# A recommendation tower on one core: two more tables looked up by matmul, and the last gram moved in between a tile's layers

### What does this kernel compute?

```python
e = jnp.stack([tbl_0[ids[:, 0]], ..., tbl_25[ids[:, 25]]], axis=1)     # 512 x 26 x 128
combined = jnp.concatenate([dense[:, None, :], e], axis=1)             # 512 x 27 x 128
interactions = jnp.einsum('bfd,bgd->bfg', combined, combined)
iu, ju = jnp.triu_indices(27, k=1)
z = interactions[:, iu, ju]                                            # 512 x 351
h = jnp.concatenate([z, dense], axis=1)                                # 512 x 479
h = jnp.maximum(h @ W_top1 + b_top1, 0.0)                              # 479 -> 512
h = jnp.maximum(h @ W_top2 + b_top2, 0.0)                              # 512 -> 256
y = h @ W_top3                                                         # 256 -> 1
```

### Which lines change?

Two more of the 1000-row tables are looked up by matmul: twelve lookups, and 14 tables gathered by 56 indirect DMAs. The last two lookups are cut by samples: the first 256 samples (tiles 0 and 1) ahead of gram 0, the second 256 behind it, each set of 16 matmuls into `hid_ps`, between turns 6, 7 and 8 and ahead of gram 1; gram 2 waits for them. The turns are 4, 4, 4 and 2 blocks for each tile, six of them among the lookups. Gram 3 moves from behind layers 2 to between the second and the third chunk of layer 1 of tile 2; tile 3 then runs its layers in `hid_ps`, `turn_ps` and parts of `gram_ps`, without warm-up matmuls. The ids of the first two lookups arrive as two rows and are spread over the partitions by two matmuls, not by a broadcast DMA; ScalarE's function table is loaded by a first small activation. The zero fills of `feat` and `pairs` move on VectorE from ahead of the lookups to behind them. The first layer's weights are loaded in pieces behind the lookups 5 to 10, and the 24 warm-up matmul instructions behind gram 0 and as many behind gram 3 are gone.

```diff
-MATMUL_TABLES = [1, 8, 14, 17, 18, 19, 20, 21, 22, 23]
+MATMUL_TABLES = [1, 8, 14, 17, 18, 19, 20, 21, 22, 23, 24, 25]
...
-DVE_CHUNKS = [6, 6, 7, 6, 7, 6, 7, 6, 7, 6]
+DVE_CHUNKS = [6, 6, 7, 6, 7, 6, 7, 6, 7, 6, 7, 6]
...
-TURNS = ([(t, a, a + GROUP) for t in range(TILES - 1) for a in range(0, GATHERS, GROUP)]
-         + [(TILES - 1, 0, 4), (TILES - 1, 4, 8), (TILES - 1, 8, 12), (TILES - 1, 12, 15), (TILES - 1, 15, 16)])
+TURNS = [(0, 0, 4), (0, 4, 8), (0, 8, 12), (0, 12, 14), (1, 0, 4), (1, 4, 8), (1, 8, 12), (1, 12, 14), (2, 0, 4), (2, 4, 8), (2, 8, 12), (2, 12, 14), (3, 0, 4), (3, 4, 8), (3, 8, 12), (3, 12, 14)]
 TURNS_UP_TO = [sum(1 for turn in TURNS if turn[0] <= t) for t in range(TILES)]
-TURNED_BEHIND = [[], [], [0], [1], [2], [3], [4], [5], [], [6]]
-
-
-WARM_UPS = 12
+TURNED_BEHIND = [[], [], [0], [1], [], [2], [3], [], [4], [5], [], []]
+
+
+WARM_UPS = [2, 8]
...
+        spread_ps = [gram_ps[:, n * LANE // GRAM_BANKS:(n + 1) * LANE // GRAM_BANKS, :] for n in range(SPREAD)]
+
+
+        last_hid1_ps = [hid_ps[0][:, 0, :], hid_ps[1][:, 0, :], turn_ps[0][:, 0, :], turn_ps[1][:, 0, :]]
+        last_hid2_ps = [gram_ps[:, c * LANE // GRAM_BANKS:c * LANE // GRAM_BANKS + CHUNKS2, :] for c in range(CHUNKS2)]
+        last_y_ps = gram_ps[0:1, 2 * LANE // GRAM_BANKS:2 * LANE // GRAM_BANKS + 2, :]
...
+            sp.dma_start(first_ids_i[:, :], ids_rows[0:SPREAD, :]).then_inc(first_ids_in, 16)
             sp.dma_start(index[:, :, :], ids).then_inc(index_in, 16)
             for n in range(LOOKUPS):
                 if n >= RING:
                     sp.wait_ge(low_set, n - RING + 1)
                     sp.wait_ge(onehot_set_s, n - RING + 1)
-                sp.dma_start(ids_i[n % RING][:, :], ids_rows[n:n + 1, :].to_broadcast([P, BATCH])).then_inc(ids_in[n], 16)
+                if n >= SPREAD:
+                    sp.dma_start(ids_sb[n % RING].bitcast(i32)[:, :],
+                                 ids_rows[n:n + 1, :].to_broadcast([P, BATCH])).then_inc(ids_in[n], 16)
                 for h in range(2):
                     sp.dma_start(table_sb[n % RING][:, h * HALF:(h + 1) * HALF],
                                  padded[n, :, h * HALF:(h + 1) * HALF]).then_inc(table_in[h][n], 16)
-                if n == RING:
+                if n == RING + 1:
                     sp.dma_start(dense_rows[:, :], dense_t).then_inc(dense_in, 16)
+                if n == RING + 2:
                     sp.dma_start(dense_sb[:, :], dense_pair_columns).then_inc(small_in, 16)
-            sp.dma_start(w1_sb[:, :, :], w1).then_inc(w1_in, 16)
+            for s in range(SLOTS + 1):
+                sp.wait_ge(lookup_done, WHOLE - SLOTS + s)
+                sp.dma_start(w1_sb[:, s, :], w1[:, s, :]).then_inc(w1_in[s], 16)
...
+            def samples(n):
+                return BATCH if n < WHOLE else HALF_BATCH
+
+            def lookup_bank(n):
+                return lookup_ps[n % 2][:, 0:samples(n) // STEP, :]
+
             def look_up(n):
                 if n >= 2:
                     pe.wait_ge(lookup_out, n - 1)
@@ -212,10 +247,20 @@
                             pe.wait_ge(onehot_set_v, DVE_BEFORE[n] + c + 1)
                         elif part == 0:
                             pe.wait_ge(onehot_set_s, n + 1)
-                        last = nc.tensor.matmul(lookup_ps[n % 2], parts[n % 2][:, part, c * DIM:(c + 1) * DIM],
-                                                onehot[n % 2][:, c, :].rearrange("p (a b) -> p a b", b=STEP), start=(part == 0 and c == 0),
+                        last = nc.tensor.matmul(lookup_bank(n), parts[n % 2][:, part, c * DIM:(c + 1) * DIM],
+                                                onehot[n % 2][:, c, 0:samples(n)].rearrange("p (a b) -> p a b", b=STEP),
+                                                start=(part == 0 and c == 0),
                                                 stop=(part == PARTS - 1 and c == ROW_CHUNKS - 1))
                 last.then_inc(lookup_done, 1)
+
+            def look_up_rest(n):
+                for part in range(PARTS):
+                    for c in range(ROW_CHUNKS):
+                        last = nc.tensor.matmul(hid_ps[n % 2][:, :, :], parts[n % 2][:, part, c * DIM:(c + 1) * DIM],
+                                                onehot[n % 2][:, c, HALF_BATCH:].rearrange("p (a b) -> p a b", b=P),
+                                                start=(part == 0 and c == 0),
+                                                stop=(part == PARTS - 1 and c == ROW_CHUNKS - 1))
+                last.then_inc(rest_done, 1)
...
                     pe.wait_ge(lookup_out, LOOKUPS)
                     pe.wait_ge(dense_out, 1)
                     pe.wait_ge(rest_set, 1)
-                else:
+                elif t == 2:
+                    pe.wait_ge(rest_out, LOOKUPS - WHOLE)
+                if t >= 1:
                     pe.wait_ge(pairs_out_v, t)
                     pe.wait_ge(pairs_out_s, 2 * t)
...
+            def layer1(t, c):
+                if c >= 2:
+                    pe.wait_ge(hid1_out, CHUNKS1 * t + (c - 1))
+                elif t == 0:
+                    pe.wait_ge(rest_out, c + 1)
+                elif c == 1:
+                    pe.wait_ge(y_out, t)
+                else:
+                    pe.wait_ge(hid2_out, CHUNKS2 * t)
+                layer1_dense(t, c, hid1_ps[c])
+                if c == 0:
+                    pe.wait_ge(pairs_out_v, t + 1)
+                    pe.wait_ge(pairs_out_s, 2 * t + 2)
+                layer1_pairs(t, c, hid1_ps[c])
...
+            def last_layers(t):
+                pe.wait_ge(y_out, t)
+                for c in range(CHUNKS1):
+                    layer1_dense(t, c, last_hid1_ps[c])
+                pe.wait_ge(pairs_out_v, t + 1)
+                pe.wait_ge(pairs_out_s, 2 * t + 2)
+                for c in range(CHUNKS1):
+                    layer1_pairs(t, c, last_hid1_ps[c])
+                for k in range(CHUNKS1):
+                    pe.wait_ge(hid1_out, t * CHUNKS1 + (k + 1))
+                    for c in range(CHUNKS2):
+                        product = nc.tensor.matmul(last_hid2_ps[c], w2_sb[:, k, c * P:(c + 1) * P],
+                                                   hid1[:, k, :].rearrange("p (a b) -> p a b", b=STEP),
+                                                   start=(k == 0), stop=(k == CHUNKS1 - 1))
+                        if k == CHUNKS1 - 1:
+                            product.then_inc(hid2_done, 1)
+                for k in range(CHUNKS2):
+                    pe.wait_ge(hid2_out, t * CHUNKS2 + (k + 1))
+                    last = nc.tensor.matmul(last_y_ps, w3_sb[:, k:k + 1],
+                                            hid2[:, k, :].rearrange("p (a b) -> p a b", b=STEP),
+                                            start=(k == 0), stop=(k == CHUNKS2 - 1))
+                last.then_inc(y_done, 1)
+
             def keep_warm(count):
                 for _ in range(count):
                     nc.tensor.matmul(hid1_ps[1], ident[:, :], ident[:, :], start=True, stop=True)
 
             pe.wait_ge(ident_set, 2)
-            keep_warm(WARM_UPS)
-            for n in range(LOOKUPS):
+            keep_warm(WARM_UPS[0])
+            pe.wait_ge(pick_set, 1)
+            pe.wait_ge(first_ids_cast, 1)
+            for n in range(SPREAD):
+                nc.tensor.matmul(spread_ps[n], pick[:, n:n + 1].to_broadcast([SPREAD, P]),
+                                 first_ids[:, :].rearrange("p (a b) -> p a b", b=STEP),
+                                 start=True, stop=True).then_inc(spread_done, 1)
+            keep_warm(WARM_UPS[1])
+            for n in range(WHOLE):
                 look_up(n)
                 for k in TURNED_BEHIND[n]:
                     turn(k)
+            look_up(LOOKUPS - 2)
+            look_up(LOOKUPS - 1)
+            gram(0)
+            turn(6)
+            look_up_rest(LOOKUPS - 2)
             turn(7)
-            gram(0)
-            keep_warm(WARM_WAIT)
+            look_up_rest(LOOKUPS - 1)
             turn(8)
             gram(1)
-            pe.wait_ge(w1_in, 16)
+            for s in range(SLOTS + 1):
+                pe.wait_ge(w1_in[s], 16)
             pe.wait_ge(w2_in, 16)
             pe.wait_ge(small_in, 64)
             layers(0, 9, 10)
             turn(11)
             gram(2)
             layers(1, 12, 13)
-            layers(2, 14, 15)
-            turn(16)
+            layer1(2, 0)
+            layer1(2, 1)
+            turn(14)
+            turn(15)
             gram(3)
-            pe.wait_ge(y_out, TILES - 1)
-            keep_warm(WARM_WAIT)
-            layer1(3, None)
+            layer1(2, 2)
+            layer1(2, 3)
             for k in range(CHUNKS1):
-                last_layer2(3, k)
-            layer3(3)
+                layer2(2, k)
+            layer3(2)
+            last_layers(3)
...
-            nc.vector.memset(feat[:, :, FEATURES:LANE, :], 0.0).then_inc(rest_set, 1)
-            for n in range(2):
```

(100 more changed lines are left out.)

25 lines of the change are left out of this document (14 added, 11 removed).

### What does the profiler show before the change?

One profiled execution on the slowest core, in us unless ns is written; L12 is line 12 of the kernel. 1 busy time (PEld: TensorE's weight loads), 2 busy tenths in 40 slices (PEclk: granted clock), 3 DMA queues, 4 the chain that ended last, 5 costly groups with the idle time before them and its releaser, 6 DMA issues.

```text
span 126.5 us, 2695 instructions
## 1 busy us (share of the span) xinstructions
PE 110.9 (88%) x1080; PEld 98.8 (78%) x1080; DVE 66.3 (52%) x154; ACT 67.9 (54%) x157; POOL 72.8 (58%) x71
## 2 busy tenths in 40 slices
PE   4939999999990899999939998989999998966993
PEld 4927888788860778889929998689998987966991
DVE  5869899999999607410690292204920100292000
ACT  0399879899799007822660287314845222291222
POOL 3878888889878878878787878777750000000000
PEclk9995999999998569999996899999999999996799
DMA  3899999877999212112121212122210000000000
GB/s 59 270 360 384 341 380 238 261 241 251 218 432 342 65 44 53 48 44 65 49 61 43 67 41 62 41 66 53 57 51 12 5 0 0 5 0 0 0 0 1
DMA packets 7533, 14.90 MB, mean 118 GB/s; under 512 B 2145, under 2 KB 2145, under 8 KB 7394
## 3 DMA queue, kind: packets, MB, share of 16 engines
q1 hardware_dynamic: 5474, 10.55, 25.8%
q0 software_dynamic: 2048, 4.20, 12.1%
HBM read 14.74 MB, written 0.00 MB: 117 GB/s over the span
## 4 chain that ended last, share of the span: by engine, by line
PE 53%; POOL 21%; DVE 8%; issue 7%; DMA 7%; ACT 4%; DVEq 0%
POOL rows L194 21%; PE gram_ps L243 14%; PE hid_ps L255 14%; PE gram_ps L215 10%; DVE pairs L353 7%; DMA rows<-tbl,index 5%; PE hid_ps L278 5%; PE turn_ps L226 4%; PE hid_ps L250 3%; PE hid_ps L299 2%; ACT pairs L353 2%; DMA index<-ids 1%; PE turn_ps L290 1%; ACT hid L484 1%; ACT hid L478 1%
## 5 line engine op out<-in xcount | busy, mean ns | idle before, releaser
L194 POOL DMA_INDIRECT rows<-tbl,index x64 | 72.0, 1125 | 20.5 <-issue 19.2
L215 PE MATMUL gram_ps<-onehot,parts 128*128 128x512 f32 x160 | 42.0, 422 | 2.0 <-ACT parts L452 2.0
L215 PEld LDWEIGHTS gram_ps<-onehot,parts 128*128 128x128 f32 x160 | 32.2, 205 | 9.2 <-ACT parts L452 2.2
L385 DVE TENSOR_SCALAR onehot<-ids_i,row_id 128x512 fp32r<-128x512 int32 x64 | 26.4, 481 | 5.8 <-PE gram_ps L215 5.4
L353 DVE COPY pairs<-gram_ps 27x160 f32<-27x160 f32 (+2 forms) x64 | 19.2, 300 | 19.4 <-PE gram_ps L243 13.1
L353 ACT COPY pairs<-gram_ps 27x160 f32<-27x160 f32 (+2 forms) x64 | 17.4, 272 | 19.2 <-PE gram_ps L243 14.1
L255 PE MATMUL hid_ps<-pairs,w_sb 128*128 128x128 f32 x160 | 22.1, 288 | 2.0 <-DVE pairs L353 2.0
L255 PEld LDWEIGHTS hid_ps<-pairs,w_sb 128*128 128x128 f32 x160 | 20.6, 204 | 2.2 <-DVE pairs L353 2.2
L243 PE MATMUL gram_ps<-feat 128*64 128x54 f32 x512 | 17.7, 233 | 3.1 <-DVE pairs L353 2.0
L243 PEld LDWEIGHTS gram_ps<-feat 128*64 128x64 f32 x512 | 17.3, 149 | 3.9 <-issue 3.3
L345 DVE COPY feat<-turn_ps 128x512 f32<-128x512 f32 (+1 forms) x9 | 5.9, 651 | 20.8 <-PE turn_ps L226 20.7
(11 more groups left out here) (25 smaller groups left out, 39.2 us busy)
## 6 DMA issues: line engine op xcount, KB each, us to landing
table_sb<-padded SPq DMA_DIRECT2D x20, 256.0 KB, 5.2
ids_i<-ids_rows SPq DMA_DIRECT2D x10, 256.0 KB, 4.7
w_sb<-w SPq DMA_DIRECT2D x1, 1536.0 KB, 9.0
rows<-tbl,index POOLq DMA_INDIRECT x64, 4.0
w_sb<-w SPq DMA_DIRECT2D x1, 512.0 KB, 8.6
dense_rows<-dense_t SPq DMA_DIRECT2D x1, 256.0 KB, 6.6
dense_sb<-dense_pair_columns SPq DMA_DIRECT2D x1, 256.0 KB, 6.7
index<-ids SPq DMA_DIRECT2D x1, 52.0 KB, 1.8
```

Of the source, the lines that this page charges most:

```text
L194: pool.indirect_dma_start(rows[:, t, n, :], None, tables[f], bass.IndirectOffsetOnAxis(ap=index[:, t, f:f + 1], axis=0),).then_inc(gathere ...
L215: last = nc.tensor.matmul(lookup_ps[n % 2], parts[n % 2][:, part, c * DIM:(c + 1) * DIM], onehot[n % 2][:, c, :].rearrange("p (a b) -> p a ...
L385: nc.vector.tensor_scalar(onehot[n % 2][:, c, :], ids_i[n % RING][:, :], row_id[:, c:c + 1], None, ALU.is_equal).then_inc(onehot_set_v, 1)
```

### What were the times without the change?

| what | us |
|---|---|
| median of three runs (126.23 to 128.99) | 127.2 |
| the profiled execution: its own time / its span | 128.33 / 126.5 |
| mean granted clock of TensorE in it | 0.933 |
| TensorE busy / VectorE busy / ScalarE busy / GpSimd busy | 110.9 / 66.3 / 67.9 / 72.8 |
| first lookup matmul begins | 8.50 |
| one lookup's 16 matmuls at full granted clock | 3.93 |
| gram 0 begins, ends | 56.84, 60.90 |
| warm-up matmuls behind gram 0; behind gram 3 | 2.94; 2.94 |
| gram 2 begins; layers 1 end | 82.82; 96.12 |
| first multiplication of layers 3 by pairs begins; last matmul ends | 114.87; 124.61 |
| gathers issued by GpSimd | 64, 1.125 each and 0.30 between |

### What was predicted before the run?

TensorE and VectorE share the bound before gram 0, then TensorE with two waits for copies out of the grams. Gains of 1.5 to 2 us up to gram 2 and 4 at the end, about 6, give 121.2 us, range 118.8 to 124.2.

### Did it help?

Run time went down by 4.6%.

| what | before | after |
|---|---|---|
| median of ten runs (lowest to highest), us | 127.86 (126.23 to 130.75) | 121.4 (120.43 to 122.91) |
| ratio, 95% interval | | 0.9543 (0.9497 to 0.9589) |
| profiled execution: time / span, us | 128.33 / 126.5 | 120.49 / 118.3 |
| mean granted clock of TensorE in it | 0.933 | 1.000 |
| first lookup matmul begins | 8.50 | 7.36 |

The change is faster by 4.6%, about 5.8 us. Here and in the experiments the ratio compares the faster runs of both kernels, since some executions take longer, so it is not the quotient of the medians, which differ by 6.5 us.

A forecast was written before the change was run, and what follows sets the result against it.

The forecast's parts named there:

- Without eight gathers the wait for rows and the slow lookup behind it go: Ahead of gram 0, with 56 gathers: the 3.75 us wait goes, the lookup takes 3.93 not 5.97, 5.8 us in all.
- VectorE, not TensorE, sets when gram 0 begins, near 55.5: Ahead of gram 0: TensorE could begin near 52, VectorE's lookups and fill hold it until 55.5, about 1 us earlier than before.
- Turn 6 delays the pairs by about 1.2 us, and gram 1 takes 4.1: Behind gram 0: VectorE copies turn 6 before the pairs, 1.2 us delay; gram 1 takes 4.1 instead of 5.56 us.
- Up to gram 2, 1.5 to 2 us gained: From the start up to gram 2: 1.5 to 2 us gained in all.
- VectorE's term: Ahead of gram 0: twelve lookups some 46 us of VectorE, done about 53.5, then its 2.19 us fill; gram 0 near 55.5.
- At the end, 4 us net: Behind gram 3: some 5 us of layers 2 fill the gap; less a late pairs copy and two short waits, 4 net.
- About 6 us, 121.2 us: Whole kernel: the gains up to gram 2 and at the end together about 6 us, giving 121.2 us.
- The other side: TensorE idles around the halves and its clock drops through grams 0 and 1: Twelve lookups through gram 1: VectorE and ScalarE fall behind, 5 us lost, 126.3 us; chance of within 2% 0.11.

### Why was the prediction right, and where its sum was off?

The main cause: ahead of gram 1 TensorE waited for rows that were gathered too slowly, and two tables taken off that path are cheaper as lookups. With these two tables gathered again (64 gathers, and warm-up matmuls in place of the second halves) and the rest as changed, the kernel took 125.89 us, ratio 0.987 (0.973 to 1.002), not told apart from the kernel before; the full change has 0.954. TensorE then waited 7.4 us for gathered rows, against 0.41 after the change and 3.75 before, and gram 1 ended at 71.92 us, no earlier than before (71.79); after the full change it ended at 68.49. With the two tables left out altogether the kernel took 115.36 us; so they cost 10.5 us as gathers and 6.0 as lookups. The second cause is the place of gram 3: with the old end put back alone the kernel took 124.66 us, ratio 0.978, and from the end of layers 1 to the last matmul it took 26.25 us instead of 23.76. A third gain goes with the first: TensorE's granted clock. It was 1.00 in the profiled execution after the change, and 1.00 too with the old end put back, but 0.972 with the two tables gathered again and 0.933 before.

- *Without eight gathers the wait for rows and the slow lookup behind it go.* They went, but for the most part not for that reason. The wait fell from 3.75 to 0.41 us, and the lookup behind it from 5.97 to 3.91. Yet the rows that this turn waited for were issued at 35.00 us before and at 35.97 after, and landed 6.5 us later in both. TensorE came to the turn later, since it now stands behind nine lookups and not seven. With the two tables gathered again, in the new places of the turns, the waits ahead of gram 0 were 0.86 and 0.99 us and gram 0 began at 49.96; the waits came back behind it, 1.16, 1.77 and 2.65 us. So eight gathers fewer pay ahead of gram 1, a place that the prediction did not name. The wait itself was no accident of one execution, but its place was: in the old kernel with longer warm-ups only it was 1.43 and 3.06 us at two turns of the lookups, with warm-ups ahead of turn 4 too it was 5.84 us at one.
- *VectorE, not TensorE, sets when gram 0 begins, near 55.5.* The mechanism was right, by a small margin, and the size was off: gram 0 began at 53.84. I had VectorE done with its last low part at 53.5; it was done at 51.02. It began at 4.41, not near 5. Less the three copies of turns (about 0.6 each) and the dense copy (0.37), the stretch of 46.6 us leaves 44.4 for twelve lookups, 3.70 each instead of the 3.85 that I had added up from durations which overlap by 0.07 to 0.08 us each. Its fill of 2.19 us then ended 0.14 us ahead of gram 0, as forecast. ScalarE was nearly as late: its copy of the last lookup ended 0.34 us ahead of the fill, and TensorE had waited 1.18 us for its one-hots, which the prediction left out. That halves for TensorE are whole one-hots for VectorE shows with the last two lookups run whole: 2.8 us more of TensorE's work ahead of gram 0 cost 1.57 us there.
- *Turn 6 delays the pairs by about 1.2 us, and gram 1 takes 4.1.* Right: from gram 0's end to gram 1's begin it is 6.52 us instead of 5.33, and gram 1 takes 4.07 instead of 5.56. The second halves cost nothing behind gram 0, as forecast: with the two lookups run whole, and none of their work there, that stretch is 6.49 us.
- *Up to gram 2, 1.5 to 2 us gained.* Too small: the traces show 3.57 (82.82 to 79.25), and the difference is VectorE's term above.
- *At the end, 4 us net.* The traces show 4.73 (28.49 to 23.76 from the end of layers 1 to the last matmul). At the full clock the old kernel's last stretch takes 26.86, as the old kernel with 20 calls of warm-ups instead of 12 behind grams 0 and 3 shows, so 3.1 are the order of work and 1.6 the clock; with the old end put back alone the order was worth 2.5. The cost that was named came too: ScalarE's last copies of pairs hold up the second layer's activation, and TensorE waits 1.49 us for it, then 0.35 for the copy of tile 2's result.
- *About 6 us, 121.2 us.* Measured 121.4, but that is luck in part. The terms were read from a trace, and the spans of the two traces differ by 8.2 us, so the sum was 2.2 us too small: 1.6 to 2.1 in VectorE's term up to gram 2, 0.7 at the end. The medians differ by less than the traces, 6.5 us, because the profiled execution before lay 0.5 us above its median (128.33 against 127.86), the one after 0.9 below its own (120.49 against 121.4), and 0.4 lies outside the spans. And the 6 us were taken from the median of the first three runs, 127.2, where ten runs have 127.86. These errors went against each other.
- *The other side: TensorE idles around the halves and its clock drops through grams 0 and 1.* It did idle, 1.18 and 0.89 us ahead of gram 0 and 1.46 ahead of gram 1, but the granted clock stayed at 1.00 and both grams took 4.06 and 4.07 us.

What is not settled is how the 5.8 us of the measured ratio split between order and clock. Longer warm-ups behind grams 0 and 3 of the old kernel, and nothing else, gave back 3.1 us in the trace behind gram 0, but that kernel's median was 126.25 us beside 128.12, a difference less than the scatter. The best run of the kernel before on that chip had a granted clock of 0.986 and a span of 122.9 us; the changed kernel at 1.0 has 118.3 to 119.3. They are 3.6 to 4.6 us apart, a little of it still the clock, but these are runs on different chips. Nor were the earlier start of the lookups (7.36 against 8.50), the new places of the turns and the loading of the first layer's weights in pieces tried each by itself. Before, these weights came as one load of 1536 KB, issued at 31.51 us and landed 9.0 us later, and most of the long wait for rows (37.78 to 41.53) fell into that time.

### What carries over to other kernels?

When a slow path (here one gather for each table and tile) feeds a busy one, ask for the price of a unit of work on both, by leaving the unit out altogether: two tables cost 10.5 us gathered and 6.0 looked up, though the lookups use the busiest engine. When a wait goes, see whether what was awaited came earlier or the waiting engine later: here the rows came 1 us later. Splitting work for one engine frees less than its share when a second engine needs its full time for it: half a lookup for TensorE was a whole one-hot for VectorE, and 2.8 us less work freed 1.57. Fill a wait for copies out with the next piece of the other tile's work rather than with warm-up matmuls, and take the size of a loss from several executions where it hangs on DMA landings or on the clock.

### What did the runs show of the hardware?

The granted clock after a wait is not a matter of that wait's length alone. TensorE waited 2.03 us, behind the same 24 warm-up matmuls, ahead of tile 3's first pairs both in the kernel before and with the old end put back; the ten matmuls behind it took 2.43 us in the first (half clock: 1.2 of 2.4 GHz, 0.52 granted over the 2.1 us that follow) and 1.38 in the second (1.00 granted). The Trainium skill's page "TensorE: Matmul & The Clock Gate", in "Part 1: The HAM clock gate", says that the gate watches the engine's recent activity in a window that runs freely, so that the point of a change moves from run to run; these two traces agree with that in kind, 2.43 against 1.38 us behind the same wait.

In the changed kernel a gather takes GpSimd 0.94 us and 0.30 between once the tables are loaded, but single ones took up to 3.97 us while tables were loaded, and landing took 2.4 to 7.0 us. The begins of its 56 gathers lie 85.2 us apart, 1.55 from one to the next; with the two tables left out, and so not loaded either, 81.2 us, 1.48. By these two traces the loads of two more tables take back about 4 us (85.2 less 81.2) of the time that eight gathers fewer save.
